# Two-stage recurrent kernel: reset gate's recurrent products as three 64-column parts, and some loads moved in the queue

## The edit

`is_joint` makes the reset gate (g = 1) use, in all 128 steps, the form that every gate has in the last 16: 32 matmuls of 64 columns (low and high weights by the high state), then 16 of 64 columns (high weights by the low state), all into one place, and one VectorE operation instead of two for each half of the gate. The order of the gates in a step (by `joint` in the TensorE program) stays. Apart from that, the staged weights are loaded one half chunk sooner and the three `condition` products come one half chunk sooner; two of the three second weight loads are issued at the last chunk, ahead of a store of the first stage's output; and the four `x1_lo(1, e)` operations are put between the evictions of pass b, not behind them.

```diff
--- before.py
+++ after.py
@@ -29,6 +29,7 @@
 FILL = 18
 WARM = 14
 JOINT = T - 2 * TC
+RESET = 1
 LAST = (3, 6, 7)
 PRODUCTS = ((0, 0), (1, 0), (0, 1))
 
@@ -117,7 +118,7 @@
         W1_ORDER = [(g, half) for half in range(2) for g in range(3)]
         C_ORDER = (1, 2, 0)
         C_STAGE = {1: CR, 2: CH, 0: CZ}
-        C_PAIR = {25: 1, 28: 2, 29: 0}
+        C_PAIR = {24: 1, 27: 2, 28: 0}
         W2_ORDER = (1, 0, 2)
 
         def split_place(r):
@@ -221,6 +222,10 @@
             j, tt = divmod(t, TC)
             return number(j, 2 * tt // TC if j == NCH - 1 else None, g, KT - 1) + 1
 
+        def is_joint(t, g):
+
+            return t < JOINT and g != RESET
+
         def steps_of(part):
             return slice(0, TC) if part is None else slice(part * TC // 2, (part + 1) * TC // 2)
 
@@ -272,6 +277,10 @@
             sp.wait_ge(s_w1lo, 5)
             load_stage(SPLIT[1])
 
+            def load_w2(i):
+                sp.wait_ge(d_w2s[i], 16)
+                sp.dma_start(W2[:, i], w2d[i].rearrange("p (h k n) -> p h k n", h=2, k=KT)).then_inc(d_w2[i], 16)
+
             for q in range(NQ):
                 c, h = divmod(q, 2)
                 if h == 0 and c >= 1:
@@ -279,16 +288,21 @@
 
                         sp.wait_ge(s_px, 2 * c)
                         sp.dma_start(xbuf[(c + 2) % 3], x[c + 2]).then_inc(d_x[(c + 2) % 3], 16)
+                    if c == NCH - 1:
+
+                        sp.wait_ge(s_mm[0], 4 * NCH)
+                        load_w2(0)
+                        load_w2(1)
                     sp.wait_ge(s_x1, 2 * c)
                     sp.dma_start(x1d[:, :, c - 1, :].rearrange("j p n -> p j n"),
                                  x1c[(c - 1) % 2].rearrange("p (j n) -> p j n", j=NCH)).then_inc(d_x1d[(c - 1) % 2], 16)
-                if q >= 6 and q % 4 == 2 and (q - 6) // 4 < 6:
-                    r = (q - 6) // 4
+                if q >= 5 and q % 4 == 1 and (q - 5) // 4 < 6:
+                    r = (q - 5) // 4
                     sp.wait_ge(s_slo, 2 * (r + 1))
                     if r < 3:
                         sp.dma_start(w2d[r].rearrange("p (h k n) -> p h k n", h=2, k=KT), U[:, r]).then_inc(d_w2s[r], 16)
                     load_stage((*SPLIT[2:], CR, CZ)[r])
-                if q == 26:
+                if q == 25:
                     sp.wait_ge(s_cmm, 1)
                     load_stage(CH)
                 if q == 2 * EARLY + 1:
@@ -299,14 +313,6 @@
                     sp.dma_start(raw[0][:, 0:EARLY * 128].rearrange("p (c n) -> p c n", n=128),
                                  x1d[0, :, 0:EARLY]).then_inc(d_x1r[0], 16)
 
-            def load_w2(i):
-                sp.wait_ge(d_w2s[i], 16)
-                sp.dma_start(W2[:, i], w2d[i].rearrange("p (h k n) -> p h k n", h=2, k=KT)).then_inc(d_w2[i], 16)
-
-
-            sp.wait_ge(s_mm[0], 4 * NCH)
-            load_w2(0)
-            load_w2(1)
             sp.wait_ge(s_mm[1], 4 * NCH)
             load_w2(2)
             sp.wait_ge(s_x1, NQ)
@@ -705,8 +711,9 @@
                 evacuate_a(n)
             for n in range(12):
                 evacuate_b(n)
-            for e in range(KT):
-                x1_lo(1, e)
+                if n % KT == KT - 1 and n < 2 * KT:
+                    for e in range(2):
+                        x1_lo(1, n // KT * 2 + e)
 
             def evacuate(j, part, g, e):
                 i = number(j, part, g, e)
@@ -726,7 +733,7 @@
 
             def add_x(t, dst, b, g, es, s_high, s_done, count):
                 j, tt = divmod(t, TC)
-                joint = t < JOINT
+                joint = is_joint(t, g)
                 w = 2 * B if joint else B
                 src = ps[b][:, 0:len(es) * w].rearrange("p (e b) -> p e b", e=len(es))
                 xx = XP[j % 2][:, g, es[0]:es[-1] + 1, tt * B:(tt + 1) * B]
```

## The computation

```python
# stage 1
f, i = sigmoid(x @ W_f.T + b_f), sigmoid(x @ W_i.T + b_i)
s = f + i + EPS
L = cumsum(log(f / s + EPS), axis=1)
P = concatenate([zeros, L], axis=1)
hidden = cumsum(exp(L[:, -1:] - P[:, :-1]) * (i / s) * (x @ W_h.T + b_h), axis=1)
x = x + hidden + exp(L) * cond[:, None, :]
# stage 2
def step(h, (xzt, xrt, xht)):          # x @ W_z, x @ W_r, x @ W for one t
    z = sigmoid(xzt + h @ U_z + vz)    # vz = cond @ C_z + b_z, and so on
    r = sigmoid(xrt + h @ U_r + vr)
    hh = tanh(xht + (r * h) @ U + vh)
    return (1 - z) * h + z * hh
x = x + scan(step, zeros, ...)
```

## The kernel as it stood

| | |
|---|---|
| time, median of 3 runs | 1659.54 us (1658.69 to 1660.99) |
| the profiled execution's own time | 1659.05 us |
| its span | 1657.2 us |
| busy: PE, DVE, ACT, POOL | 97%, 87%, 50%, 13% |
| chain that ended last | PE 49%, DVE 34%, issue 12%, ACT 4% |
| first stage's last matmuls (L847) | end near 557.9 us |
| pass a (L865) | starts at 561.30 us, PE idle 3.42 us before |
| step 0, first matmul (L912) | 593.90 us, PE idle 1.00 us before, released by DVE L683 |
| step 112, first matmul (L912) | 1537.25 us |
| mean granted TensorE clock | 0.993 of full speed |

### Profiler output for the unedited kernel

One profiled execution on the slowest core, in us unless ns is written; L12 is line 12 of the kernel. 1 busy time (PEld: TensorE's weight loads), 2 busy tenths in 40 slices (PEclk: granted clock), 3 DMA queues, 4 the chain that ended last, 5 costly groups with the idle time before them and its releaser, 6 DMA issues.

```text
span 1657.2 us, 43994 instructions
## 1 busy us (share of the span) xinstructions
PE 1602.1 (97%) x18062; PEld 1224.0 (74%) x18062; DVE 1449.6 (87%) x3424; ACT 829.5 (50%) x1869; POOL 213.5 (13%) x270
## 2 busy tenths in 40 slices
PE   9999999999989999999999999999999999999997
PEld 6888888888868666766767767676676676776886
DVE  5899999999867979899898998998989989899776
ACT  5999998998857723323233233332332323323322
POOL 0000000000000011111111111111111111111221
PEclk9999999999979999999999999999999999999999
DMA  5112332142121220110100101101011010000000
GB/s 206 52 51 102 94 110 102 51 128 76 52 102 48 104 105 2 53 53 2 53 27 27 53 2 53 53 2 53 2 52 53 2 53 29 26 27 2 29 28 28
DMA packets 46472, 88.93 MB, mean 54 GB/s; under 512 B 1728, under 2 KB 37952, under 8 KB 38592
## 3 DMA queue, kind: packets, MB, share of 16 engines
q1 hardware_dynamic: 46272, 86.13, 14.9%
HBM read 49.43 MB, written 36.70 MB: 52 GB/s over the span
## 4 chain that ended last, share of the span: by engine, by line
PE 49%; DVE 34%; issue 12%; ACT 4%; DMA 0%; DVEq 0%; SPq 0%
PE ps L847 32%; DVE ST L739 11%; PE ps L896 7%; DVE ST L744 5%; PE ps L924 4%; PE ps L912 3%; DVE HL L783 2%; DVE ST L759 2%; ACT ST L490 2%; DVE RL L758 2%; DVE AR L722 2%; DVE XP L722 2%; DVE ST L789 2%; DVE HL L793 2%; PE ps L865 2%
## 5 line engine op out<-in xcount | busy, mean ns | idle before, releaser
L847 PE MATMUL ps<-XS,W 128*128 128x512 f32 x2304 | 527.4, 391 | 2.6 <-ACT XS L356 2.6
L847 PEld LDWEIGHTS ps<-XS,W 128*128 128x128 f32 x2304 | 434.9, 189 | 94.1 <-issue 2.7
L896 PE MATMUL ps<-XB,W 128*128 128x512 f16 (+1 forms) x1296 | 272.4, 356 | 0.0
L924 PE MATMUL ps<-HL,U 128*128 128x128 f16 (+1 forms) x4096 | 254.4, 216 | 0.0
L896 PE MATMUL ps<-AR,W 128*128 128x512 f16 x1008 | 235.8, 379 | 0.0
L744 DVE SCALAR_TENSOR_TENSOR ST<-ps,dn,ST 128x128 f32<-128x128 f32 (+1 forms) x560 | 211.3, 377 | 19.7
L490 ACT ACTIVATE ST<-ST 128x128 f32<-128x128 f32 x256 | 78.4, 309 | 291.2 <-DVE ST L744 253.8
L924 PEld LDWEIGHTS ps<-HL,U 128*128 128x128 f16 x4096 | 219.8, 98 | 0.1
L896 PEld LDWEIGHTS ps<-XB,W 128*128 128x128 f16 x1296 | 120.0, 97 | 96.7
L912 PEld LDWEIGHTS ps<-HL,U 128*128 128x128 f16 x4608 | 161.6, 98 | 35.7 <-issue 8.0
L492 ACT ACTIVATE ST<-ST 128x256 f32<-128x256 f32 x128 | 53.3, 416 | 266.3 <-DVE ST L744 239.9
(11 more groups left out here) (88 smaller groups left out, 1961.0 us busy)
## 6 DMA issues: line engine op xcount, KB each, us to landing
x_scratch<-AR SPq DMA_DIRECT2D x16, 1024.0 KB, 7.0
raw<-x_scratch SPq DMA_DIRECT2D x12, 1024.0 KB, 4.9
out_y<-raw SPq DMA_DIRECT2D x11, 1024.0 KB, 4.0
raw<-in_x SPq DMA_DIRECT2D x10, 1024.0 KB, 5.2
ST<-in_x SPq DMA_DIRECT2D x5, 1024.0 KB, 5.6
out_y<-AR SPq DMA_DIRECT2D x4, 1024.0 KB, 4.8
w_scratch<-U SPq DMA_DIRECT2D x3, 1024.0 KB, 9.5
W<-w_scratch SPq DMA_DIRECT2D x3, 1024.0 KB, 8.9
```

Source lines behind the costliest of these rows:

```text
L847: op = pe.matmul(ps[b][:, :], W[:, g, wp, k, e * P:(e + 1) * P], XS[:, c % 2, xp, k, :], start=n == 0, stop=n == 11)
L896: op = pe.matmul(ps[PB[i % 3]][:, 0:m], second_weights(W2_ORDER.index(g), wp, k, e), x, start=n == 0, stop=n == 11)
L924: op = pe.matmul(ps[b][:, col:col + per], U[:, g, 0, k, e * P:(e + 1) * P], S[:, k] if joint else S[:, k, 1], start=False, stop=closes, sk ...
```

## Forecast, written ahead of the run

TensorE, but not alone, was taken to bound steps 0 to 111. There -46 + 6 + 4 = -36 us, with -1 us for the second weights and nothing for staged loads: 1622 us, 8 times in 10 between 1612 and 1636 us.

## Timing with the edit

Change in run time: -3.4%.

The changed kernel takes 1602.37 us (median, 1602.05 to 1603.24) against 1659.32 us: ratio 0.9656, 95% interval 0.9639 to 0.9673. The profiled execution's span is 1600.3 us. That is 57 us less, 20 us more than forecast, and outside the range.

A forecast was written before the change was run, and what follows sets the result against it.

The forecast's parts named there:

- The steps: Steps 0 to 111: two VectorE additions fewer per step end nearly all TensorE waits for r*h; -46 + 6 + 4 = -36 us.
- The 6 us left for remaining waits: Steps 0 to 111: waits that stay after the change, 0.2 us in two steps of every eight, 6 us in all.
- The 4 us for TensorE: Steps 0 to 111: 48 64-column matmuls take 1.40 us against 1.36 us before, adding 0.04 us a step, 4 us in all.
- The staged loads: First stage: asking for the staged weights earlier moves nothing that TensorE waits for; no gain counted.
- The second weights: Ahead of pass a: asked for some 3.5 us sooner, they close the 3.42 us gap; step 0 starts about where it did; -1 us.
- The way to the other side: Steps 0 to 111: 64-column products at 39 ns add 60 us, time about 1674 us; slower given 0.05.

## Looking back

### Why the prediction was wrong

The kernel became 57 us faster for two reasons. The larger one, 43.5 us, is that VectorE's dropped additions ended TensorE's waits for r*h (the reset gate times the state) in steps 0 to 111; the prediction named it rightly. The other, 13 us in the first stage, is that weights loaded sooner ended a stop of TensorE and the slow stretch behind it; the prediction set it at nothing. The time forecast was 1622 us, with a range of 1612 to 1636 us, and 1602.37 us were measured: the 13 us would have left the range by themselves (1609 us), and the first cause was also sized 7.5 us too small.

**The steps: mechanism right, size short.** The prediction said that TensorE waits, in steps where VectorE also empties a bank of a projection and splits inputs, for the reset gate's additions, and that dropping two of four dependent additions removes nearly all of it: -46 us, with 6 us of waits left, and 4 us for 64-column matmuls, so -36 us. Steps 0 to 111 went from 943.35 to 899.85 us, -43.5 us; with the reset gate's form alone the kernel took 1615.54 us, 43.4 us under before. When each of the reset gate's additions was done twice with the new products kept, the steps took 950.57 us. So with the new products in place the additions give 50.7 us; the new products without the saved additions cost 7.2 us.
- The 6 us left for remaining waits was the first mis-sized term. The two steps in eight with most work on VectorE fell from 8.94 us to 8.06 or 8.07 us, where 0.2 us over the undisturbed step of 8.01 us had been allowed. That is 0.06 us in two of eight steps, 1.7 us in all.
- The 4 us for TensorE was the second. The form itself did cost what was worked out: 32 and 16 matmuls of 64 columns take 0.93 and 0.47 us, where 16 of 64 and 16 of 128 columns took 0.46 and 0.89 us. But an undisturbed step stayed at 8.00 to 8.01 us. In it, the candidate's second products started 0.50 us after its first ones before the change, and start 0.46 or 0.47 us after them now. In one such step before, VectorE ended r*h's low part at 1027.39 us and TensorE took it up at 1027.45 us; in the same step after, 994.31 and 994.90 us. So even the "undisturbed" step hid a wait of 0.03 to 0.04 us, which went too.
- The two terms make 8 us; step 0, which still takes 9.25 us, gives about one of them back.

**The staged loads: the step that failed.** The prediction said that asking for the staged weights sooner (weights that the first stage loads ahead into a staging buffer) moves nothing that TensorE waits for, and so put them at 0 us. The trace of before says otherwise. The queue asked for `c2h`, the weights of the second product with `cond`, only at 470.87 us, as they stood behind an input load and a store that wait for VectorE, and behind 3.94 us of issuing another load. They landed 8.6 us later. That product stopped TensorE for 7.37 us, its own 32 matmuls then took 7.06 us in place of 3.68, and the next 72 took 18.89 us in place of 16.61: 7.37 + 3.38 + 2.28 = 13.0 us. With only the staged loads moved, the kernel took 1646.67 us, 12.3 us under before, and the stop was gone; with the whole queue change and the old reset gate it took 1647.12 us. The page of the kernel before showed it: a 7 in the row of the granted clock (PEclk) in the middle of the first stage, while the products that were stopped (L820) do not stand among its costly groups. The prediction speaks only of the gap at the end of this stage.

**The low clock is part of the price of a stop.** Of those 13 us 5.7 are not the stop but what followed it at a granted clock of 0.50 (1.2 GHz). The Trainium skill, "TensorE: Matmul & The Clock Gate", Part 1, says that the array's clock falls to 1.2 GHz when the engine is idle and that activity brings it back to 2.4 GHz; the trace agrees, with 0.50 granted from 480 to 490 us, behind the stop, and 1.00 again from 500 to 505 us.

**The second weights: right in effect, and the reason seen in part.** The prediction said that the 3.42 us gap ahead of pass a (the first input products of stage 2) closes with the second weights asked for sooner and is given back before step 0, all but 1 us. It closed (they were asked for at 536.38 in place of 553.11 us, and with only the staged loads moved the gap stayed, at 3.09 us; no run moved the second weights alone), and the stretch from pass a to step 0 grew by 3.66 us, from 32.60 to 36.26 us. The input splits, moved among the last evictions, waited 2.18 us for inputs still in transfer, and TensorE stood 4.65 us behind them and then took 1.68 us for 32 matmuls that take 0.93 us in later steps, at a granted clock of 0.50 from 580.5 to 583 us. With the splits back behind the evictions step 0 started at 577.04 us in place of 580.61 us; it then held a stop of 2.08 us whose cause stays open, and step 1 was 2.6 us sooner. So the sooner second weights and the moved splits work against each other here. That the splits' move is a loss in the total is likely (1599.67 us without it, ratio 0.9634 against 0.9656) but not settled, since the intervals of the ratios overlap.

**The way to the other side** was that 64-column matmuls go at 39 ns each. They did not: 32 of them take 0.93 us, 29 ns each, as in step 112 of the kernel before. The prediction put this rival at about 1674 us; by its own terms (60 us on top, and the 6 us and the 1 us kept) it is about 1678 us.

### What to carry to other kernels

Read every stop of the bounding engine on the page, however short beside the span, and add the stretch at low clock behind it; a load that stands in a queue behind waits for another engine is a likely cause. When an engine looks 97% busy, measure its period from start to start in a quiet and in a loaded repetition: here 8.01 us in the quiet steps against 8.42 us on the mean (8.94 us in the most loaded) showed 46 us in 112 steps that the busy share hides. An operation dropped from the chain that feeds the bounding engine can pay far more than its form costs that engine, and work put into a "free" gap has to have its input there by then.

### What was not expected of the hardware

- The clock does not always fall behind a short stop. Ahead of pass a TensorE stood 3.42 us in the kernel before, and the granted clock stayed 1.00 behind it; with the staged loads alone it stood 3.09 us, the clock was 0.50 from 549 to 553 us, and pass a took 30.26 us in place of 27.40. Between these two executions that is 2.9 us of pass a; what decides it no run here shows. The length of the stop alone does not: with the reset gate's form alone it was 3.10 us, and the granted clock stayed at 1.00 behind it.
- The time of a matmul went with its columns here even where each had its own 128x128 weights to load: 16 of 128 columns in 0.89 us are 56 ns each, and 32 of 64 columns in 0.93 us are 29 ns each. The Trainium skill, "TensorE: Matmul & The Clock Gate", Back-to-back issue gap, gives about 81 ns for a sustained stream of weight loads and matmuls at N=128, and 56 ns without them; here the measurement is at the lower figure.
